# Edges drawn in two steps from 16 sections, and a graph loop with two groups in its body

### What is the reference?

```python
# edge_index: randint (2, 262144) in [0, 16384); x has only M = 64*51 = 3264 rows
h = (x_flat @ W_gat).reshape(M, HEADS, NUM_EXPERTS)          # 4 heads x 4
src = concatenate([edge_index[0], loops]); dst = concatenate([edge_index[1], loops])
a_src = (h * att_src).sum(-1); a_dst = (h * att_dst).sum(-1)
e = leaky_relu(a_src[src] + a_dst[dst], 0.2)
ee = exp(e - segment_max(e, dst)[dst])
denom = segment_sum(ee, dst)
agg = segment_sum(h[src] * (ee / (denom[dst] + 1e-16))[:, :, None], dst)
```

### What does the change do?

The sort now has 16 sections of 128. A batch takes the 16 highest keys of each section (two rounds of MAX8 and MATCH_REPLACE) into a list of 256 candidates, and from that list a second loop draws eight at a time, two groups to a trip, as many trips as the fullest row's total needs. The graph loop has two groups in its body instead of four and looks one group ahead instead of two; the pick stands before the sums.

```diff
-    SORTS = 2
-    SC = EC // SORTS
+    SECTIONS = 16
+    SC = EC // SECTIONS
+    BATCH = 16
+    BATCHES = SC // BATCH
+    CANDIDATES = SECTIONS * BATCH
     SLOTS = 8
-    DEPTH = 4
-    LEAD = 2
+    DEPTH = 2
+    LEAD = 1
...
-                nc.vector.tensor_reduce(count[:], fits.rearrange("p (s c) -> p s c", s=SORTS), AX.X, ALU.add).then_inc(counted, 1)
+                chain.step(nc.vector.tensor_reduce(counts[:], fits.rearrange("p (s c) -> p s c", s=SECTIONS), AX.X, ALU.add))
+                nc.vector.tensor_reduce(count[:, 0:1], counts[:], AX.X, ALU.max).then_inc(counted, 1)
+                nc.vector.tensor_reduce(count[:, 1:2], counts[:], AX.X, ALU.add).then_inc(counted, 1)
...
-            with dve.Fori(0, n_eights) as i:
-                for c, part in enumerate(sections):
-                    nc.vector.max(top8[c][:], part).then_inc(sort_done[c], 1)
-                for c, part in enumerate(sections):
-                    dve.wait_ge(sort_done[c], i * 2 + 1)
-                    nc.vector.memset(spare[:, c:c + 1], 0.0)
-                    nc.vector.tensor_copy(order[:, ds((i * SORTS + c) * 8, 8)], top8[c][:])
-                    nc.vector.match_replace(part, top8[c][:], part, -1.0).then_inc(sort_done[c], 1)
...
+            chain.step(nc.vector.tensor_scalar(most[:], most[:], float(CANDIDATES), 1.0, ALU.min, ALU.max))
+            chain.step(nc.vector.tensor_scalar(batches[:], most[:], BATCH - 1.0, None, ALU.add))
+            chain.step(nc.vector.tensor_scalar(batches[:], batches[:], 4, None, ALU.arith_shift_right))
+            chain.step(nc.vector.tensor_copy(count[:], batches[:]))
+            for j in range(BATCHES + 1):
+                nc.vector.tensor_scalar(starts[:, j:j + 1], count[:, 1:2], float(j), None, ALU.mult)
+            chain.step(nc.vector.tensor_tensor(trips[:], count[:, 0:1], count[:, 1:2], ALU.mult))
+            n_batches = dve.value_load(batches[0:1, 0:1], min_val=1, max_val=BATCHES)
...
+            with dve.Fori(0, n_batches) as b:
+                for a in range(2):
+                    for c, part in enumerate(sections):
+                        ins = nc.vector.max(candidates[:, a, c], part)
+                    ins.then_inc(picked8, 1)
+                    dve.wait_ge(picked8, b * 4 + (2 * a + 1))
+                    nc.vector.memset(spare[:, 2:3], 0.0)
+                    for c, part in enumerate(sections):
+                        ins = nc.vector.match_replace(part, candidates[:, a, c], part, -1.0)
+                    ins.then_inc(picked8, 1)
...
+                first = dve.value_load(starts[0:1, ds(b, 1)], min_val=0, max_val=MAX_TRIPS - 1)
+                last = dve.value_load(starts[0:1, ds(b + 1, 1)], min_val=1, max_val=MAX_TRIPS)
+                with dve.Fori(first, last) as i:
+                    for h in range(2):
+                        nc.vector.max(top8[h][:], drawn).then_inc(drawn8, 1)
+                        dve.wait_ge(drawn8, i * 4 + (2 * h + 1))
+                        nc.vector.memset(spare[:, h:h + 1], 0.0)
+                        nc.vector.tensor_copy(order[:, ds((i * 2 + h) * 8, 8)], top8[h][:])
+                        nc.vector.match_replace(drawn, top8[h][:], drawn, -1.0).then_inc(drawn8, 1)
+                        dve.wait_ge(drawn8, i * 4 + (2 * h + 2))
+                        nc.vector.memset(spare[:, 3:4], 0.0)
...
@@ TensorE's loop
                     turn(q + LEAD)
+                    pe.wait_ge(turned_copied, g1 + LEAD)
+                    pick(q + LEAD)
                     for j in range(SLOTS):
...
                     mm.then_inc(summed, 1)
-                    pe.wait_ge(turned_copied, g1 + LEAD)
-                    pe.wait_ge(picks_read, g1)
-                    pick(q + LEAD)
...
@@ VectorE's loop
-                    dve.wait_ge(summed, g1 + 2)
+                    dve.wait_ge(summed, g1 + LEAD)
                     masks(q + LEAD, i * (DEPTH * SLOTS) + SLOTS * (q + LEAD))
```

More of the change, by code:

```diff
@@ L212, in vit_tower @@
     last_edges = sb("last_edges", [LOW, HIGH])
-    eights = sb("eights", [P, SORTS], I32)
+    batches = sb("batches", [P, 2], I32)
+    starts = sb("starts", [P, BATCHES + 1], I32)
     trips = sb("trips", [P, 1], I32)
@@ L239, in tokens_and_keys @@
         counted_edges, picks = local("counted_edges", [P, P]), local("picks", [P, 2, LOW])
-        top8, spare = [local("top8_%d" % c, [P, 8]) for c in range(SORTS)], local("spare", [1, SORTS + 1])
-        count, most = local("count", [P, SORTS]), local("most", [P, SORTS])
+        candidates = local("candidates", [P, 2, SECTIONS, 8])
+        top8, spare = [local("top8_%d" % c, [P, 8]) for c in range(2)], local("spare", [1, 4])
+        counts, count, most = local("counts", [P, SECTIONS]), local("count", [P, 2]), local("most", [P, 2])
         tok_loaded = mark("tok_loaded")
@@ L249, in tokens_and_keys @@
         dve_done, consts_done, pool_done = mark("dve_done"), mark("consts_done"), mark("pool_done")
-        sort_done = [mark("sort_done") for c in range(SORTS)]
+        picked8, drawn8 = mark("picked8"), mark("drawn8")
         def by_digit(x, e):
@@ L299, in _ @@
                                     pattern=[[-1, P]], channel_multiplier=1).then_inc(consts_done, 1)
-            pool.wait_ge(counted, 1)
+            pool.wait_ge(counted, 2)
             nc.gpsimd.partition_all_reduce(most[:], count[:], P, bass.bass_isa.ReduceOp.max).then_inc(most_known, 1)
@@ L435, in _ @@
             dve.wait_ge(most_known, 1)
[L436 to L444, removed]
-            with dve.Fori(0, n_eights) as i:
-                for c, part in enumerate(sections):
-                    nc.vector.max(top8[c][:], part).then_inc(sort_done[c], 1)
-                for c, part in enumerate(sections):
-                    dve.wait_ge(sort_done[c], i * 2 + 1)
-                    nc.vector.memset(spare[:, c:c + 1], 0.0)
-                    nc.vector.tensor_copy(order[:, ds((i * SORTS + c) * 8, 8)], top8[c][:])
-                    nc.vector.match_replace(part, top8[c][:], part, -1.0).then_inc(sort_done[c], 1)
-                for c in range(SORTS):
-                    dve.wait_ge(sort_done[c], i * 2 + 2)
-                nc.vector.memset(spare[:, SORTS:SORTS + 1], 0.0)
+            chain.step(nc.vector.tensor_scalar(most[:], most[:], float(CANDIDATES), 1.0, ALU.min, ALU.max))
@@ new lines, in _ @@
+            n_batches = dve.value_load(batches[0:1, 0:1], min_val=1, max_val=BATCHES)
+            sections = [key[:, c * SC:(c + 1) * SC] for c in range(SECTIONS)]
+            drawn = candidates[:].rearrange("p a s e -> p (a s e)")
+            with dve.Fori(0, n_batches) as b:
[8 more added lines that the diff above has]
+                    ins.then_inc(picked8, 1)
+                    dve.wait_ge(picked8, b * 4 + (2 * a + 2))
+                    nc.vector.memset(spare[:, 2:3], 0.0)
+                first = dve.value_load(starts[0:1, ds(b, 1)], min_val=0, max_val=MAX_TRIPS - 1)
[9 more added lines that the diff above has]
+                        nc.vector.memset(spare[:, 3:4], 0.0)
@@ L880, in graph_gates @@
         ring = lambda name, n, shape, dt=F32: [local2("%s%d" % (name, q), shape, dt) for q in range(n)]
-        idx = ring("idx", DEPTH, [P, SLOTS], U32)
+        idx = ring("idx", 2, [P, SLOTS], U32)
         got = ring("got", DEPTH, [P, SLOTS, FIELDS])
@@ L922, in _ @@
                             pool.sem_inc(pool_passed, 1)
-                            nc.gpsimd.tensor_copy(idx[(q + 1) % DEPTH][:],
+                            nc.gpsimd.tensor_copy(idx[(q + 1) % 2][:],
                                                   edge_src[:, ds(i * (DEPTH * SLOTS) + SLOTS * (q + 1), SLOTS)]).then_inc(idx_ready, 1)
```

### Where does the old version spend its time?

The page is one execution under the profiler, slowest core; times in us unless marked ns, Lnnn a source line. Parts: engine busy times, 40 slices in busy tenths (PEclk is TensorE's granted clock), DMA queues, the critical chain, the costliest instruction groups (busy, mean ns, idle before and its releaser), DMA issues. The chain is left out here.

```text
span 1224.5 us, 18990 instructions
## 1 busy us (share of the span) xinstructions
PE 915.3 (75%) x7093; PEld 656.0 (54%) x7093; DVE 804.0 (66%) x1589; ACT 364.9 (30%) x603; POOL 224.3 (18%) x200
## 2 busy tenths in 40 slices
PE   0996489846988982945659947395986799977996
PEld 0996448845777771233446416363776455542332
DVE  7999934336888876749962997725233588734556
ACT  3443032111101113420023010314552556654551
POOL 2000050007777740000000917001000000000000
PEclk9998695567999996986658988567555789977998
DMA  9850006000001110000000000000000000000001
GB/s 212 155 98 14 1 10 153 18 9 9 8 8 8 8 5 0 1 1 0 1 1 1 0 0 1 1 1 1 1 0 0 1 2 2 2 0 1 2 1 28
DMA packets 39661, 23.30 MB, mean 19 GB/s; under 512 B 21670, under 2 KB 38054, under 8 KB 39334
## 3 DMA queue, kind: packets, MB, share of 16 engines
q1 hardware_dynamic: 35494, 21.00, 8.4%
q0 software_dynamic: 4096, 1.32, 1.7%
HBM read 21.20 MB, written 1.10 MB: 18 GB/s over the span
## 5 line engine op out<-in xcount | busy, mean ns | idle before, releaser
L917 POOL DMA_INDIRECT got<-node_table,idx x128 | 128.9, 1007 | 37.4 <-issue 34.0
L963 PE MATMUL psum<-placed,is_lo 128*128 128x260 f32 x512 | 120.8, 396 | 16.5 <-DVE placed L1045 16.5
L963 PEld LDWEIGHTS psum<-placed,is_lo 128*128 128x128 f32 x512 | 99.2, 196 | 35.3 <-DVE placed L1045 20.0
L326 PE MATMUL psum<-hi_masks,lo_masks 128*128 128x128 fp8e4 x1024 | 59.6, 222 | 27.9 <-DVE hi_masks L410 27.4
L1045 DVE TENSOR_TENSOR placed<-is_hi,psum 128x2080 f32<-128x2080 f32 x32 | 72.8, 2318 | 2.5 <-DVE psum L1038 2.2
L326 PEld LDWEIGHTS psum<-hi_masks,lo_masks 128*128 128x128 fp8e4 x1024 | 58.7, 99 | 29.3 <-DVE hi_masks L410 27.8
L1310 ACT ACTIVATE e_hidden<-psum,w_f3b 128x832 f32<-128x832 f32 x64 | 57.8, 950 | 47.8 <-PE psum L1253 47.8
L1253 PE MATMUL psum<-x_stacked,padded 64*128 64x416 f32 x256 | 58.9, 582 | 4.1 <-ACT e_hidden L1310 2.2
L314 PE MATMUL psum<-by_col,w_tok 64*64 64x204 f32 x800 | 37.3, 342 | 31.3 <-ACT by_col L365 30.8
L1840 DVE COPY mine<-w_f2w 128x129 f32 x128 | 25.2, 241 | 53.6 <-ACT h L1885 36.2
L548 PE MATMUL psum<-ident,tok 128*64 128x128 f32 x130 | 23.6, 366 | 47.6 <-DVE tok L521 47.6
(11 more groups left out here) (485 smaller groups left out, 2013.5 us busy)
## 6 DMA issues: line engine op xcount, KB each, us to landing
rows<-in_x SPq DMA_DIRECT2D x48, 224.0 KB, 6.6
got<-node_table,idx POOLq DMA_INDIRECT x128, 2.5
padded<-in_L_ffn_W SPq DMA_DIRECT2D x17, 64.0 KB, 2.3
e_dst<-in_L_ffn_edge_index SPq DMA_DIRECT2D x1, 1024.0 KB, 4.9
e_src<-in_L_ffn_edge_index SPq DMA_DIRECT2D x1, 1024.0 KB, 7.5
w_tok<-in_L_tok_weight SPq DMA_DIRECT2D x2, 400.0 KB, 8.8
w_f1wd<-in_L_ffn_Wd SPq DMA_DIRECT2D x2, 256.0 KB, 4.0
w_f3w<-in_L_ffn_W SPq DMA_DIRECT2D x8, 64.0 KB, 2.2
```

The costliest lines, as they stand in the source:

```text
L326: mm = nc.tensor.matmul(bank(4)[:, 0:P], lo[:, P * j:P * (j + 1)], hi[:, :, 8 * j:8 * j + 8], start=(c == 0 and j == 0), stop=(c == COUNTI ...
L917: nc.gpsimd.indirect_dma_start(got[q][:, j, :], None, table, bass.IndirectOffsetOnAxis(ap=idx[q][:, j:j + 1], axis=0)).then_inc(gathered[q ...
L963: mm = nc.tensor.matmul(bank(4 + k)[:, 0:260], is_lo[q][:, j, :], placed[q % 2][:, j, k * HALF:(k + 1) * HALF, :].rearrange("p t f -> p (t ...
```

### How long did it take before?

| | before |
|---|---|
| time, median of 3 runs (lowest to highest) | 1223.01 us (1220.78 to 1224.36) |
| the profiled execution: its time, its span | 1226.31 us, 1224.5 us |
| busy PE / DVE / ACT / POOL | 915.3 / 804.0 / 364.9 / 224.3 us |
| mean granted TensorE clock | 0.804 of full speed |

### What did the forecast say?

VectorE's sort and the graph loop were taken as the serial stretches on the path, the loop bound by a 12.5 us ring instead of GpSimd. Sort 4 us gained, loop about 5 lost: near zero, 1224 us, range 1211 to 1240.

### Did it help?

New time over old: 1.0105, so slower.

| | before | after |
|---|---|---|
| time, median of 10 runs each (lowest to highest) | 1223.2 us (1219.52 to 1225.22) | 1237.51 us (1228.81 to 1240.35) |
| the profiled execution: its time, its span | 1226.31, 1224.5 us | 1232.84, 1231.1 us |
| busy PE / DVE / POOL | 915.3 / 804.0 / 224.3 us | 906.4 / 776.2 / 201.0 us |

The kernel became slower: the ratio is 1.0105, 95% interval 1.0078 to 1.0132, about 13 us. TensorE, VectorE and GpSimd are all busy for a shorter time, and yet the end comes later: what grew is waiting.

A forecast was written before the change was run, and what follows sets the result against it.

The forecast's parts named there:

- the three outcomes: Whole kernel: faster by over 0.3% 0.31, within 0.3% 0.25, slower by over 0.3% 0.44.
- The sum: Whole kernel: sort gains 4 us, graph loop loses about 5 us, up to 8; together near zero, 1224 us.
- The sort: VectorE's sort: about 16 us for the sections, then dependent trips; about 39 us in place of 43, 4 us gained.
- the seven trips: Sort's second loop: 7 trips of 2.9 us expected, from some 104 edges in the fullest of 128 rows.
- the register loads: Sort: extra register loads, counted within the about 39 us without a size of their own.
- The round at the full clock: Graph loop: sums, masks, turn, copy, pick and hand-overs in series, 12.5 us per group; 14 groups take 175 us against 166.
- an allowance that no row gives: Graph loop: filling at the start stays, unused last pick no longer follows the sums; about 5 us lost, up to 8.
- The clock: Graph loop: TensorE, idle twice per ring, may be granted a lower clock; ring 13.5 us, 1237 us; no separate chance.
- two ways to a slower time: Graph loop: lower TensorE clock, or hand-overs costing 1 us more per group; ring 13.5 us, 1237 us; no separate chance.
- this slower way: Graph loop: lower TensorE clock or dearer hand-overs make the ring 13.5 us and the kernel 1237 us; no separate chance.

### Why the prediction held, and where its steps were off

The forecast was 1224 us, within 1211 to 1240, with "slower" as the likeliest of the three outcomes; 1237.5 us were measured, 1.0105 of the time before. The direction and the range held. The sum missed by 13.5 us: it came out near zero since it gave the clock nothing.

*The main cause* is the length of the rings of buffers for masks, gathered rows and indices. The change shortened them from four to two, and with two, the masks of the next group overwrite those that the sums of the last group read; so VectorE has to wait for these sums before it makes the one-hot masks, and TensorE then waits for the masks, transposes them ("turn"), and waits again for ScalarE's copy of the result before it picks the destination terms ("pick") and sums the messages ("sums"). One such round followed the other, in 12.3 us at the full clock and 13.7 at the lower one, instead of at GpSimd's pace of 10.4 for the eight gathers of a group, with VectorE idle for 55.7 us ahead of the masks. With the same 14 groups written out without a loop, rings of two gave 1231.9 us, and rings of four, with the wait for the sums that goes with them, 1192.1 us, all else alike: 40 us.

*The sort.* Forecast: 39 us in place of 43. Measured: 35.8 in place of 43.0. The single operations were right (16 MAX8 over 128 elements in 3.2 us, 0.2 each), and so were the seven trips (the 0.21 us between short operations, which the forecast started from, stands in the timeline before at 87.66 to 88.09 us, not in the rows shown); a trip took 2.7 us, not 2.9, and the register loads less than allowed for. With the new sort and the old graph loop the kernel took 1214.95 us, 7 to 8 us less than before, where the forecast had 4.

On these short operations the Trainium skill, *Perfetto Trace Analysis*, section "Optimizing Scalar/DVE Operations", gives about 60 ns for the data-access overhead of a VectorE instruction on SBUF. The trace agrees, by an estimate from two sizes: the sixteen start 0.193 us apart ((3.19 - 0.29) / 15, the last one's 0.29 taken off), those over 1024 elements 1.13 us apart (2.35 less the 1.218 of one), which leaves 0.193 - 128 x (1.13 - 0.193) / 896 = 0.06 us.

*The round at the full clock.* Forecast: 12.5 us, from sums 7.2, masks 1.5, turn, copy, pick and hand-overs (the terms add up to 12.6). Measured: 12.3 us where the clock was full. This was read rightly from the rows, but put down to the look-ahead of one group; the run with rings of four and one group of look-ahead (10.3 us per group) shows that the rings did it. From 14 such rounds, 175 us, against 166 before, the forecast went to a loss of 5 us by an allowance that no row gives. At the full clock that was near: with TensorE's pauses filled by products of zeros the loop took 188.3 us against 185.5 before, 3 us lost.

*The clock.* This term was mis-sized: the sum gave it nothing, and it was named only as one of two ways to a slower time, 1 us more per round, 13.5 us, and 1237 us in all. Behind TensorE's pauses of 1.8 and 1.1 us in each round the granted clock fell to 0.52 for the pick (2.26 us in place of 1.27) and the start of the sums (7.65 us for all of them in place of 7.24), in eleven of the fourteen groups, 1.4 us each. With the pauses filled the loop took 188.3 us in place of 204.3 and the kernel 1219.2 us. This is what the forecast of a 5 us loss in the loop lacked; 18.8 were measured.

That the time came within 1 us of this slower way's 1237 is in part luck. It gave the sort 4 us, where 7 to 8 came, and the clock 14 us, where 16 to 17 came, and single runs of the changed kernel lie between 1228.8 and 1240.4 us.

The Trainium skill, *TensorE: Matmul & The Clock Gate*, says in "What's actually happening" that the clock has two levels, 1.2 and 2.4 GHz, and in "A second HAM failure mode: psum-queue depth-cycling" that short idle times between groups of matmuls can make it swing between them, at a cost in throughput. The trace agrees with both: the pick took 1.27 or 2.26 us, and the second came back in every round from 321 us on.

*The sum, as the runs have it*, from 1222 us of the kernel before: the sort gives 7 to 8 us, two groups fewer give another 20 to 23 (1192.1 and 1194.6 us in the two kernels with 14 groups and rings of four), the round in series at the full clock takes 25 to 27 (1219.2 us with the pauses filled), and the lower clock 16 to 17 (the loop's 204.3 against 188.3 us, the ratios 1.0105 against 0.9969). A gain of about 30 us was paid for with about 43.

What stays open: how much of the rings' 40 us lies with the masks' ring and how much with those of the gathered rows and indices, which were lengthened together; rings of four for the masks alone were not tried. In the changed kernel GpSimd, too, stood idle, for 35.9 us, until VectorE had given back buffers of gathered rows. The waits still point at the masks: VectorE waited 55.7 us for the sums, in 13 groups, and 6.2 us for gathers, in two.

### What carries over to other kernels?

When buffers of a loop are cut, write down what each one's next writer waits for, and follow that wait once around: here masks, turn, copy, pick and sums came to stand in series, and the sum of its parts, 12.3 us, was above the pace of the engine that had been binding. The look-ahead and the length of the rings are two things, and here a look-ahead of one was enough once the rings let the masks be written while the sums still read. And cost TensorE's parts in such a round at both clocks: here, with two waits in each round, it lost the full clock in eleven rounds of fourteen.

### What did the runs show of the hardware?

Work added to TensorE made the kernel faster: five products of zeros per group, about 2.3 us of TensorE's time (an estimate from the sums, whose 16 products of the same size take 7.24 us), took 16 us from the loop, since with them the pick took 1.27 us, at the full clock, in every round but the first.

The same pauses did not always lower the clock. In the changed kernel the rounds whose picks began at 297 and 309 us had the pauses of 1.7 to 1.8 and 1.1 us too and ran at the full clock (pick 1.27 us); from 321 us on every round had the slow pick. With the loop written out, slow and fast picks took turns at first, and then all were slow. In the kernel before, one pause of 1.4 to 1.5 us in each of seven groups in a row (326 to 391 us) left the clock at 1.0; in the group behind them, with pauses of 0.25 and 1.6 us, it fell to 0.58 and 0.56 (402 to 406 us), and the sums took 8.97 us in place of 7.28. What decides it was not tried.
